# A fused AdaLN block with gated attention and routed experts: the order and the pieces of the first input transfers

## What was changed

The constants no longer come in one transfer: the identity goes alone, ones are written by VectorE, and the rest follows behind the loads of the third and fourth chunk of x. The last part of `wmod` moves from ScalarE's queue to that place in SyncE's queue. The weights of q, k and v are three transfers with a semaphore each, and the router's weights go between those of k and v. The bound is taken over the weights of q, then over those of k, and one instruction combines the two with the scale. The order of the columns in `consts` changes so that the late part is contiguous.

```diff
--- before.py
+++ after.py
@@ -55,7 +55,7 @@
 
 COLS = {}
 _at = 0
-for _name, _n in (("ident", P), ("before", P), ("ones", P), ("slot_no", P), ("tile_no", TA + 1), ("late_no", TB), ("weight8", NE),
+for _name, _n in (("ident", P), ("ones", P), ("before", P), ("slot_no", P), ("tile_no", TA + 1), ("late_no", TB), ("weight8", NE),
                   ("token_code", NCH), ("late_unit", UNITS)):
     COLS[_name] = (_at, _at + _n)
     _at += _n
@@ -298,7 +298,7 @@
         gamma_sb, fixed = small[:, 0:1], small[:, 8:10]
         x_scale, x_unscale = small[:, 12:13], small[:, 13:14]
         b1_max, b1_all, x_all = small[:, 16:16 + NE], small[:, 24:24 + NE], small[:, 32:34]
-        w_most = small[:, 34:35]
+        w_most, k_most = small[:, 34:35], small[:, 52:53]
         bits, x_most = small[:, 36:37], small[:, 40:44]
         hid_unit, y_unit = small[:, 44:45], small[:, 45:46]
         filler = sb("filler", [P, 512], F16)
@@ -321,6 +321,7 @@
         ident = con("ident")
 
         s_const, s_x = sem("constants_landed"), [sem(f"x_landed_{b}") for b in range(4)]
+        s_rest, s_wq, s_wk = sem("other_constants_landed"), sem("wq_landed"), sem("wk_landed")
         s_cmod = [sem(f"wmod_part_landed_{i}") for i in range(3)]
         s_gamma, s_wqkv, s_misc, s_b2 = (sem("gamma_landed"), sem("wqkv_landed"), sem("biases_landed"),
                                          sem("b2_landed"))
@@ -496,14 +497,18 @@
                     sp.dma_start(x_sb[:, r, g % 4, 0:D],
                                  x[bass.ds(token_row(g, r), P), :]).then_inc(s_x[n % 4], 16)
                     if n == 1:
-                        sp.dma_start(cst[:], consts).then_inc(s_const, 16)
-                        sp.dma_start(wqkv_sb, wqkv).then_inc(s_wqkv, 16)
+                        sp.dma_start(cst[:, 0:P], consts[:, 0:P]).then_inc(s_const, 16)
+                        sp.dma_start(wqkv_sb[:, 0], wqkv[:, 0]).then_inc(s_wq, 16)
+                        sp.dma_start(wqkv_sb[:, 1], wqkv[:, 1]).then_inc(s_wk, 16)
+                        sp.dma_start(wr_sb[:], wr).then_inc(s_wr, 16)
+                        sp.dma_start(wqkv_sb[:, 2], wqkv[:, 2]).then_inc(s_wqkv, 16)
                         sp.dma_start(bqkv_sb[:], bqkv).then_inc(s_wqkv, 16)
-                        sp.dma_start(wr_sb[:], wr).then_inc(s_wr, 16)
                     if n == 3:
                         sp.dma_start(br_sb[:], brb).then_inc(s_misc, 16)
                         sp.dma_start(b1_sb[:], b1).then_inc(s_misc, 16)
                         sp.dma_start(wv_rows_sb, wv_rows).then_inc(s_wvr, 16)
+                        sp.dma_start(wmod_sb[:, :, 5 * D:6 * D], wmod[:, :, 5 * D:6 * D]).then_inc(s_cmod[2], 16)
+                        sp.dma_start(cst[:, 2 * P:NCONST], consts[:, 2 * P:NCONST]).then_inc(s_rest, 16)
 
                 if (k, u) in FIRST_LOADS:
                     if k < 0:
@@ -756,7 +761,7 @@
         def _(act):
 
             act.dma_start(gamma_sb, gamma).then_inc(s_gamma, 16)
-            for i, (a, b) in enumerate(((0, 2 * D), (2 * D, 5 * D), (5 * D, 6 * D))):
+            for i, (a, b) in enumerate(((0, 2 * D), (2 * D, 5 * D))):
                 act.dma_start(wmod_sb[:, :, a:b], wmod[:, :, a:b]).then_inc(s_cmod[i], 16)
             act.wait_ge(s_c, 16)
             act.activation(c_exp, c_sb, ACT.Exp, scale=-1.0).then_inc(s_cexp, 1)
@@ -857,7 +862,8 @@
                     act.activation(xn1[:, r, :], x_sb[:, r, g % 4, 0:D], ACT.Identity, bias=rs1[:, q, r, 2:3],
                                    scale=rs1[:, q, r, 1:2]).then_inc(s_xn1, 1)
                 if k == -1:
-                    act.wait_ge(s_wqkv, 32)
+                    act.wait_ge(s_wk, 16)
+                    act.wait_ge(s_wq, 16)
                     act.wait_ge(s_ss, 1)
                     for h in range(DK):
                         last = act.activation(wqk_b[:, u, 0, :, h, :], wqkv_sb[:, 0:2, h, :], ACT.Copy,
@@ -933,6 +939,7 @@
         def _(dve):
 
             dve.memset(filler[:], 0.0).then_inc(s_filler, 1)
+            dve.memset(con("ones"), 1.0)
             steps = [0]
 
             def step(ins):
@@ -1005,12 +1012,14 @@
                 dve.wait_ge(s_u, 1)
 
             def qk_bound():
-                dve.wait_ge(s_wqkv, 32)
-                dve.tensor_reduce(qk_most[:, 0:1], wqkv_sb[:, 0:2].rearrange("p m h d -> p (m h d)"), AX_X, ALU.max,
-                                  apply_absolute_value=True)
+                for of, landed, most in ((0, s_wq, qk_most[:, 0:1]), (1, s_wk, k_most)):
+                    dve.wait_ge(landed, 16)
+                    dve.tensor_reduce(most, wqkv_sb[:, of].rearrange("p h d -> p (h d)"), AX_X, ALU.max,
+                                      apply_absolute_value=True)
                 dve.wait_ge(s_modt_ready, 1)
                 step(dve.tensor_reduce(qk_most[:, 1:2], scale_at, AX_XY, ALU.max, apply_absolute_value=True))
-                dve.tensor_tensor(qk_most[:, 0:1], qk_most[:, 0:1], qk_most[:, 1:2], ALU.mult).then_inc(s_qkm, 1)
+                dve.scalar_tensor_tensor(qk_most[:, 0:1], qk_most[:, 0:1], k_most, qk_most[:, 1:2], ALU.max,
+                                         ALU.mult).then_inc(s_qkm, 1)
 
             def power_of_two(largest, scale, whole, back):
 
@@ -1141,6 +1150,7 @@
                 step(dve.scalar_tensor_tensor(w_most, b1_max[:, 0:1], float(P), w_most, ALU.mult, ALU.add))
 
             def consts16():
+                dve.wait_ge(s_rest, 16)
                 dve.tensor_copy(c16[:, 0:P], con("before"))
                 dve.tensor_copy(c16[:, P:2 * P], con("ones"))
                 step(dve.tensor_copy(c16[:, 2 * P:3 * P + TA + 1 + TB], cst[:, COLS["slot_no"][0]:COLS["late_no"][1]]))
@@ -1759,7 +1769,8 @@
                                  again(u_t[:, h].rearrange("p b e -> p (b e)"), B * NE), start=(h == 0),
                                  stop=(h == DK - 1))
             last.then_inc(s_usum, 1)
-            pe.wait_ge(s_wqkv, 32)
+            for landed in (s_wq, s_wk, s_wqkv):
+                pe.wait_ge(landed, 32 if landed is s_wqkv else 16)
             pe.wait_ge(s_modt_ready, 1)
             for m in range(3):
                 if m == 1:
```

## What the kernel has to compute

```python
mod = (_silu(L0_c) @ L0_wmod).reshape(L0_c.shape[0], 6, 1, -1)
sa, ca, ga, sb, cb, gb = (mod[:, 0], mod[:, 1], mod[:, 2], mod[:, 3], mod[:, 4], mod[:, 5])
ga = (2 * (ga >= 0) - 1) * jnp.maximum(jnp.abs(ga), 0.25)
gb = (2 * (gb >= 0) - 1) * jnp.maximum(jnp.abs(gb), 0.25)
h = _layernorm(x) * (1 + ca) + sa
# attention: q = relu(h Wq' + bq), k = relu(h Wk' + bk), v = h Wv' + bv; for each token
#   s = gamma * s + k v';  z = gamma * z + k;  y = (q s) / (q . z + 1e-6)
x = x + ga * attention(h)
h = _layernorm(x) * (1 + cb) + sb
# experts: e = argmax(h Wr' + br);  y = relu(h W1[e]' + b1[e]) W2[e]' + b2[e]
x = x + gb * experts(h)
```

## The kernel as it stood

| | |
|---|---|
| median of 3 runs | 443.0 us (440.56 to 443.2) |
| profiled execution, its own time | 441.3 us |
| profiled execution, span | 439.5 us |
| mean granted TensorE clock in it | 0.99 |
| busy in the span: PE, weight load | 94%, 84% |
| busy: VectorE, ScalarE, GpSimd | 84%, 71%, 62% |
| chain that ended last: PE, VectorE, DMA, issue | 72%, 12%, 4%, 4% |

### Its profile

One profiled execution on the slowest core, in us unless ns is written; L12 is line 12 of the kernel. 1 busy time (PEld: TensorE's weight loads), 2 busy tenths in 40 slices (PEclk: granted clock), 3 DMA queues, 4 the chain that ended last, 5 costly groups with the idle time before them and its releaser, 6 DMA issues.

```text
span 439.5 us, 14448 instructions
## 1 busy us (share of the span) xinstructions
PE 411.4 (94%) x4702; PEld 369.5 (84%) x4702; DVE 370.7 (84%) x1023; ACT 309.8 (71%) x775; POOL 272.4 (62%) x456
## 2 busy tenths in 40 slices
PE   7989899999999999887969789999999999999993
PEld 3989789999999888774858678999899999999993
DVE  3878999999999999999689998887877867867773
ACT  1557899999999889865665557777567557557770
POOL 2022688888888788747768457776646646645342
PEclk9999999999999999999989999999999999999997
DMA  8824356555555564302123123422412412220000
GB/s 280 279 99 139 139 163 195 171 170 180 170 170 169 168 199 131 130 26 84 50 70 103 50 61 98 147 75 79 144 47 69 159 41 73 66 62 28 25 21 27
DMA packets 23495, 50.06 MB, mean 114 GB/s; under 512 B 4347, under 2 KB 16892, under 8 KB 20864
## 3 DMA queue, kind: packets, MB, share of 16 engines
q1 hardware_dynamic: 17856, 34.98, 24.2%
q0 software_dynamic: 4608, 12.59, 9.4%
q10 hardware_dynamic: 960, 1.57, 1.0%
HBM read 34.45 MB, written 13.11 MB: 108 GB/s over the span
## 4 chain that ended last, share of the span: by engine, by line
PE 72%; DVE 12%; POOL 4%; DMA 4%; issue 4%; ACT 1%; POOLq 1%; DVEq 0%; ACTq 0%
PE ps_o L1965 18%; PE ps_va L1987 9%; PE ps_qk L1987 9%; PE ps_qk L1866 8%; PE ps_o L1821 5%; PE ps_kv L1828 5%; PE ps_va L1875 4%; PE ps_va L1849 3%; PE ps_o L1817 3%; DMA w<-in_wmod 2%; PE ps_k L1965 2%; DVE wqk_b L1205 2%; DMA arena<-token_rows,slot_token 2%; PE ps_k L1839 1%; PE ps_x L1731 1%
## 5 line engine op out<-in xcount | busy, mean ns | idle before, releaser
L1965 PE MATMUL ps_o<-w,arena 128*128 x840 | 100.0, 275 | 3.4 <-DVE arena L1511 2.2
L1965 PEld LDWEIGHTS ps_o<-w,arena 128*128 128x128 f16 x840 | 80.2, 99 | 15.7 <-issue 6.4
L888 ACT ACTIVATE arena<-ps_qk,arena 128x128 f32<-128x128 f32 (+1 forms) x132 | 37.4, 366 | 48.3 <-PE ps_qk L1987 43.7
L1511 DVE TENSOR_TENSOR arena<-arena 128x512 f16<-128x512 f32 (+1 forms) x66 | 48.3, 732 | 26.4 <-ACT arena L897 26.2
L742 POOL TENSOR_TENSOR arena<-arena 128x256 f32<-128x256 f32 x35 | 34.7, 991 | 43.4 <-DVE arena L1679 43.2
L748 POOL DMA_INDIRECT out_rows<-arena,slot_token x36 | 39.4, 1095 | 31.5 <-POOL arena L742 28.1
L1537 DVE COPY w<-w 128x2048 f16 x72 | 52.4, 728 | 4.0 <-PE ps_qk L1987 2.5
L1987 PE MATMUL ps_va<-arena,w 128*128 128x128 f16 (+1 forms) x864 | 53.5, 217 | 0.0
L897 ACT ACTIVATE arena<-arena 128x512 f16<-128x512 f32 (+1 forms) x72 | 45.0, 625 | 12.0 <-DVE arena L1521 9.9
L1987 PE MATMUL ps_qk<-arena,w 128*128 128x128 f16 (+1 forms) x864 | 53.0, 216 | 0.3 <-ACT arena L888 0.3
L1154 DVE SCALAR_TENSOR_TENSOR w<-w,w_scale 128x512 f16<-128x512 f32 x64 | 52.4, 822 | 0.1
(11 more groups left out here) (288 smaller groups left out, 902.0 us busy)
## 6 DMA issues: line engine op xcount, KB each, us to landing
w<-in_w_raw SPq DMA_DIRECT2D x16, 1024.0 KB, 5.4
token_rows<-arena SPq DMA_DIRECT2D x64, 128.0 KB, 2.9
arena<-in_x SPq DMA_DIRECT2D x32, 128.0 KB, 2.3
wqk_b<-w SPq DMA_DIRECT2D x3, 1024.0 KB, 4.8
b_sb<-in_b2b SPq DMA_DIRECT2D x1, 1024.0 KB, 5.1
w<-in_wmod ACTq DMA_DIRECT2D x1, 768.0 KB, 8.4
w<-in_wqkv SPq DMA_DIRECT2D x1, 768.0 KB, 8.2
arena<-token_rows,slot_token POOLq DMA_INDIRECT x36, 3.5
```

What stands on the lines that cost most here:

```text
L888: last = act.activation(hid[:, f, 0:tokens(n)], bank[("qk", "va")[h]][:, (f % 4) * P:(f % 4) * P + tokens(n)], ACT.Relu, bias=consts_now[: ...
L1511: dve.tensor_tensor(hid_parts[of], whole, hi, ALU.subtract).then_inc(s_hlo, 1)
L1965: last = pe.matmul(y[:, 0:D], hid_parts[:, r % 2, b, f, :], w[:, bass.ds(m, 1), a, f * D:(f + 1) * D].rearrange("p a d -> p (a d)"), start ...
```

## Measured

New time over old: 0.9952, so close to no change.

| | before | after |
|---|---|---|
| median of 12 runs each, run side by side | 441.29 us (440.56 to 443.2) | 439.48 us (439.08 to 440.84) |
| ratio, 95% interval | | 0.9952 (0.9937 to 0.9968) |
| profiled execution: its own time, span | 441.3 us, 439.5 us | 439.27 us, 437.5 us |

The changed kernel is faster by about half a per cent, some 2.1 us by the ratio. One thing is needed to read the numbers of this study: the executions of every kernel here but the changed one gather in two groups about 2 us apart (before: 24 runs at 440.4 to 441.8 and 9 at 442.6 to 443.1 in the later comparison), and the six traces part that way in the expert phase and not in the setup, so a median of ten runs moves with the number of runs in each group.

A forecast was written before the change was run, and what follows sets the result against it. The prediction took the setup to be bound by the second modulation part's transfer, with the q/k bound arriving nearly together. It summed 443.0 - 0.8 - 0.1 to about 442 and forecast 442.0 us, range 439.8 to 443.8.

The forecast's parts named there:

- What bounds the setup: Setup: the second modulation part's transfer, 1.86 to 10.29 us, bounds it; the q/k bound arrives at nearly the same time.
- The bound 2 us earlier: VectorE in the setup: the q/k bound comes 2 us earlier, which alone gives almost nothing.
- No gain from moving the last modulation part: ScalarE's queue: the last part was queued behind the second, so its removal should not help.
- The gain of the transfer: Second modulation part's transfer in the setup: 0.8 us gained, taken between nothing and 1.2 us.
- two cases: Second modulation part's transfer: sharing stays and gains nothing, or it gets a larger share and gains 1.2 us.
- the second case: Second modulation part beside 2 KB rows: at 240 GB/s it needs 3.2 us instead of 4.4, gaining 1.2 us.
- the transfer's own term: Second modulation part's transfer: 0.8 us gained, from shorter rival rows of 2 KB instead of 6 KB.
- Nothing gives it back: After the setup: TensorE carries most of the chain, so nothing downstream gives back the 0.8 us.
- The feared collision: One queue: late pieces and the experts' first weights collide, delaying the first attention chunks by 3 us, to 446 us.
- The base: Whole kernel before the change: 443.0 us, from which the forecast subtracts its gains.
- The last 0.1 us: Final term of the sum: a further 0.1 us subtracted, with no place in the kernel named.

The follow-up runs named there:

- the later comparison: The unchanged kernel before, in 33 executions on the same chip, against which each follow-up experiment was compared; median 441.04 us.

## Review

### Why the prediction was wrong in size and right in direction

The forecast was 442.0 us, 1.0 us below a base of 443.0, with a range from 439.8 to 443.8; measured were 439.48 us and a gain of 1.8 us by the medians, 2.1 by the ratio (1.4 to 2.8). Of the 2.5 us between forecast and measurement, 1.7 lie in the base and 0.8 in the gain.

The main cause: the second modulation part (768 KB on ScalarE's queue), which TensorE waited for, lands at 8.8 us instead of 10.29, because the rows that SyncE's queue interleaves with it are shorter and fewer; and the q/k bound (the largest absolute weight of q and k, which the scale of those weights needs), the parallel path that had ended at the same moment, is ready 2.1 us earlier and lets TensorE go on. Everything behind it moves by 1.56 us.

- What bounds the setup. The prediction put it on that transfer, with the bound arriving at nearly the same time. Right. With the transfer hastened by giving the projection weights beside it rows of 1 KB, and the bound left as it was, TensorE waited 1.54 us for the bound and the time stayed (ratio 1.0012, 0.9993 to 1.003). So the transfer alone is worth nothing. The bound alone was not run. Before the change it was ready at 13.34 us and the transposes ahead of the lane sum ended at 13.50, so an earlier bound alone had almost nothing to win. The change moves both.
- The bound 2 us earlier. Right: the reduction starts at 9.63 us instead of 11.86, and the last step of the bound at 11.01 instead of 13.18. The two pieces took 1.29 us from end to end (9.63 to 10.92) against 1.22 for the one, without idle time between them, so it is the earlier arrival that counts and not the cut into two.
- No gain from moving the last modulation part. Right: with that part put back alone, TensorE's matmuls started at 8.94 us in its timeline (8.91 in the changed kernel; the chain counts them from the end of the fillers, 9.11 and 9.07) and the second chunk at 28.38 us in both.
- The gain of the transfer. Here the size failed. The prediction weighed two cases, none if the queues share the rate as before and 1.2 us if the share follows the length of the rows, and took 0.8 between them without a reason for the weight. The share does follow the rows, and the gain was larger than even the second case. Counted as the prediction counted it, from the landing of the first modulation part, the second needed 4.4 us before the change and 3.0 after it (5.84 to 8.80 us), where the second case had 3.2 (its 175 and 240 GB/s take a KB as 1000 bytes, which changes nothing in the times); it landed 1.49 us earlier and the second attention chunk came 1.56 us earlier. With only the projection weights split, so that their rows are 2 KB and not 6 KB, the transfer took 7.4 us instead of 8.4, and the second chunk came 1.00 us earlier. With projection weights in rows of 1 KB, in the kernel before otherwise, it took 6.9 us.
- How the share shows. The Trainium skill, DMA: Bandwidth & Descriptors, section Queues, rings and completion order, states that each DMA engine goes round its queues and changes only at the end of a packet. This case's trace agrees. ScalarE's queue had 960 packets before and has 688 after, and the 272 that left are the 256 rows of the moved part and 16 more, so the profile's packet is a row. The last rows of the second part ended at 8.55, 8.90, 9.24 and 9.59 us before the change, 0.35 us apart, which is the time of one row of 3 KB (0.12 us) and one of 6 KB (0.23 us): the two queues took turns row by row.
- Which rows stood beside it. The prediction set the 6 KB rows of the projection weights against the whole transfer. The packets of the trace before show less of them: up to 8.1 us the second part ran beside x and the constants (rows of 1 and 2.4 KB) and only 20 rows of 6 KB, and 242 of its 256 rows were through. The other 14 waited between 6 KB rows until 9.59 us (the transfer counts as landed 0.7 us later). With the split alone 242 were through by 8.1 us too, but the last ended at 8.75. So what the 6 KB rows cost was the end of the transfer.
- The constants. The prediction counted the 245 KB that move out of the way only for the bound and gave them nothing in the transfer's own term; that was the missing piece. With the constants late and the projection weights in one transfer again, the modulation part landed at 9.64 us instead of 10.29, and the second chunk came 0.71 us earlier. The two effects, 1.00 and 0.71, add up to a little more than the 1.56 of both. Each is read from one trace, and two kernels that differ only in the last modulation part were 0.7 us apart in this landing (6.9 and 6.2 us), so the order of the two is likely and not certain. What limits the sum now is in part the five filler matmuls (matmuls of zeros that the kernel puts into this wait), which hold TensorE until 9.07 us: in the kernel with the last modulation part back on ScalarE's queue the transfer came 0.7 us earlier and moved nothing.
- Nothing gives it back. Right: the lead was 1.56 us at the second attention chunk and 1.59 us when the attention phase ended. The feared collision of the late pieces with the experts' first weights does not show.
- The base. The sum started from 443.0 us, the median of three runs; over 12 runs it is 441.29. Two of the three had taken 443.0 and 443.2 us, where 8 of the 12 took 440.56 to 441.36, and the profiled execution had taken 441.3. This alone puts the forecast 1.7 us too high.
- The last 0.1 us. The sum takes it off without a reason. No run shows a gain of its own for it; behind the transfer's and the bound's gain the lead stays at 1.56 to 1.59 us until the attention phase ends.

The DMA view of the first 12 us shows the count of packets of ScalarE's queue; first the kernel before, then the changed one (packets, MB, share of 16 engines):

```profile
q10 hardware_dynamic: 960, 1.57, 37.7%
```

```profile
q10 hardware_dynamic: 688, 1.31, 33.0%
```

What stays open is the rest beyond the setup's 1.56 us: 0.3 us by the difference of medians (1.81 less 1.56) and 0.5 by the ratio. It may be no work of the change. Without the 4 runs of the kernel before that took 442.8 us or more, the medians are 441.04 and 439.48 us, and their difference is 1.56 us. With the last modulation part put back, which changes nothing in the setup, the ratio was 0.9971 (0.9954 to 0.9989). Against that, the traces show a further 0.33 us among the first expert tiles, and it is not in one trace only: from the token transposes of the first expert tile to one further on (207.23 to 268.16 us before the change), the three kernels with late constants took 60.4 to 60.5 us, the kernel before 60.9, and the other two kernels with whole constants 62.7 and 62.8, in executions of 443.1 and 442.1 us. No run tells chance from cause here.

### What to carry to other kernels

When two queues load at once, look at the length of the rows in both, not only at the bytes ahead of the transfer that is waited for: in these runs the queue with the longer rows got more of the rate, so give long rows to what is needed first and short ones to what can wait. Before hastening one input, find the path that arrives at the same moment, since here the transfer was worth nothing without the bound. And once a wait has gone, look for what was put there to fill it: the five fillers are now the gate at 9.07 us.

### What the runs showed of the hardware

The share of the rate between two queues follows the length of the rows. The same 768 KB with rows of 3 KB took 8.4 us from issue to landing beside 309.5 KB of constants and rows of 6 KB, 7.4 us beside the same constants and rows of 2 KB, and 6.9 us with rows of 1 KB, at the same order of transfers. The DMA view of the ninth microsecond (8 to 9 us: packets, MB, share of 16 engines) shows the turns themselves, q1 being SyncE's queue and q10 ScalarE's. The kernel before, with rows of 6 KB in q1:

```profile
q1 hardware_dynamic: 58, 0.33, 81.1%
q10 hardware_dynamic: 59, 0.07, 20.4%
```

And the kernel before with its projection weights in rows of 1 KB:

```profile
q10 hardware_dynamic: 176, 0.18, 54.5%
q1 hardware_dynamic: 173, 0.17, 52.6%
```

The two queues send nearly the same number of packets (a few are completion writes of 4 bytes), and the bytes follow the length of the rows. Most rows of q10 in this microsecond are those of 1 KB of the last modulation part, so against 6 KB rows it gets 0.07 MB of 0.40, and against 1 KB rows 0.18 of 0.35.

A part of a few tenths of a microsecond in the setup is far below the scatter that the expert phase adds. Between the token transposes at the start of that phase and one further on (207.23 to 268.16 us before the change) the profiled executions took 60.9 us before the change and 60.5 us after it, but 62.8 us with the split alone, in an execution that itself took 442.06 us. Its trace shows, halfway through that stretch, two TensorE waits that the other two traces do not have at this tile, one for VectorE's weight copy and one for its part of the hidden layer. The kernel with rows of 1 KB, whose profiled execution took 443.08 us, has both too (0.47 and 1.79 us). With the split alone:

```profile
238.37 1.51 PE L1994 MATMUL ps_va<-arena,w 128*128 128x128 f16 x24 [0.86 <-DVE w L1543]
242.17 1.48 PE L1972 MATMUL ps_o<-w,arena 128*128 x12 [2.28 <-DVE arena L1517]
```

Such a difference of 2 us arises 200 us behind the change, and it is as large as the change's whole effect. Marks in the traces at the end of the setup told these variants apart where ten or twelve runs of the whole kernel did not.
